# Rotary rotation in a differential attention layer: partner halves by transfers inside SBUF, normalisation on ScalarE, weights waited for in parts

## The diff under test

- The rows of queries and keys are ordered on the host so that each block of 32 partitions holds one half of four heads, and its partner half is the neighbouring block of 32. Tables, biases and the mask of the next stage (`own_four_halves`, one more constant of the whole program) follow that order.
- ScalarE takes the product out of PSUM with the bias (`plain`, a ring of four). SyncE issues four transfers of 32 partitions x 2 KB for every round, from `plain` to `swapped`. VectorE multiplies both by their tables and adds them, two rounds behind for the swapped part. The permutation products are gone.
- ScalarE normalises the tiles. TensorE waits for queries' and keys' weights and biases apart from the rest, and has four PSUM buffers for its products in place of two.

```diff
-                for dst, src in ((wqk, "a1_wqk"), (bqk, "a1_bqk"), (trig, "rope_half"), (partner, "partner"), (wv, "a1_wv")):
-                    sp.dma_start(dst[:], D[src]).then_inc(weights_in, 16)
-                sp.dma_start(bv[:], D["a1_bv"].partition_broadcast(P)).then_inc(weights_in, 16)
+                for dst, src in ((bqk, "a1_bqk"), (wqk, "a1_wqk")):
+                    sp.dma_start(dst[:], D[src]).then_inc(wqk_in, 16)
+                for dst, src in ((trig, "a1_rope"), (wv, "a1_wv")):
+                    sp.dma_start(dst[:], D[src]).then_inc(rest_in, 16)
+                sp.dma_start(bv[:], D["a1_bv"].partition_broadcast(P)).then_inc(rest_in, 16)
+                for n in range(rounds):
+                    sp.wait_ge(plain_ready, n + 1)
+                    if n >= RING:
+                        sp.wait_ge(crossed_ready, n - RING + 1)
+                    for q in range(4):
+                        sp.dma_start(swapped[32 * q:32 * q + 32, n % RING], plain[32 * (q ^ 1):32 * (q ^ 1) + 32, n % RING]).then_inc(swapped_in[n % RING], 16)
...
+                def go_straight(n):
+                    dve.wait_ge(plain_ready, n + 1)
+                    if n >= RING:
+                        dve.wait_ge(rotated, n - RING + 1)
+                    dve.tensor_tensor(images(straight[:, n % RING]), images(plain[:, n % RING]), bc(trig[:, 0].unsqueeze(1), per_image),
+                                      ALU.mult).then_inc(straight_ready, 1)
...
                 def rotate(n):
 
                     g, part = n // parts, n % parts
-                    dve.wait_ge(swapped, n + 1)
+                    dve.wait_ge(swapped_in[n % RING], 64 * (n // RING + 1))
+                    if n >= 2:
+                        dve.wait_ge(rotated, n - 1)
+                    dve.tensor_tensor(images(crossed[:, n % 2]), images(swapped[:, n % RING]), bc(trig[:, 1].unsqueeze(1), per_image),
+                                      ALU.mult).then_inc(crossed_ready, 1)
+                    dve.wait_ge(crossed_ready, n + 1)
                     dve.wait_ge(straight_ready, n + 1)
-                    dve.tensor_tensor(qk[:, part, g * BANK:(g + 1) * BANK], pX[n % 2][:], straight[:, n % 3], ALU.add).then_inc(rotated, 1)
+                    dve.tensor_tensor(qk[:, part, g * BANK:(g + 1) * BANK], crossed[:, n % 2], straight[:, n % RING], ALU.add).then_inc(rotated, 1)
...
+                dve.wait_ge(rest_in, 48)
                 for n in range(rounds):
...
+                    go_straight(n)
                     if n % 2:
                         t = n // 2
                         dve.wait_ge(v_made, t + 1)
                         dve.tensor_tensor(v[:, t, :, 0:HD], pV[t % 2].rearrange("p (a d) -> p a d", d=HD),
                                           bv[:].rearrange("p (a d) -> p a d", d=HD), ALU.add).then_inc(v_ready, 1)
+                    if n >= 2:
+                        rotate(n - 2)
...
+                act.wait_ge(wqk_in, 32)
+                for n in range(rounds):
+                    g, part = n // parts, n % parts
+                    act.wait_ge(made, n + 1)
+                    if n >= RING:
+
+                        act.wait_ge(crossed_ready, n - RING + 1)
+                        act.wait_ge(straight_ready, n - RING + 1)
+                    act.activation(plain[:, n % RING], pQ[n % 4][:], ACT.Identity, bias=bqk[:, part // QCH, part % QCH:part % QCH + 1]).then_inc(plain_ready, 1)
+                    if g + 1 < groups:
+                        if part < 4:
+                            normalise(4 * (g + 1) + part)
+                        if 3 <= part < 7:
+                            copy_turned(4 * (g + 1) + part - 3)
...
-                    if n >= 2:
-                        pe.wait_ge(straight_ready, n - 1)
+                    if n >= 4:
+                        pe.wait_ge(plain_ready, n - 3)
...
-                    if n:
-                        swap(n - 1)
-                    if g + 1 < groups and n % 2 == 0 and part:
-                        turn(4 * (g + 1) + part // 2 - 1)
-                    if g + 1 < groups and part == parts - 1:
-                        turn(4 * (g + 1) + 3)
-                swap(rounds - 1)
+                    if g + 1 < groups and 2 <= part < 6:
+                        turn(4 * (g + 1) + part - 2)
```

More of the change, by code:

```diff
@@ L1485, in mask_keys @@
                     pool.wait_ge(scored, u - 1)
-                pool.tensor_tensor(km[:, u % 2], bc(keys(u).unsqueeze(2), [P, 2, 4, P]), bc(K["own_four"][:].unsqueeze(1).unsqueeze(3), [P, 2, 4, P]),
+                pool.tensor_tensor(km[:, u % 2], bc(keys(u).unsqueeze(2), [P, 2, 4, P]), bc(K["own_four_halves"][:].unsqueeze(1).unsqueeze(3), [P, 2, 4, P]),
                                    ALU.mult).then_inc(km_ready, 1)
@@ L1593, in diff_attention_project @@
 def diff_attention_project(nc, D, K, h, qk, v):
+    RING = 4
     with Stage(nc, "a1p") as S:
@@ L1602, in diff_attention_project @@
         bqk, bv = S.sb("bqk", [P, 2, QCH]), S.sb("bv", [P, DIM])
-        trig, partner = S.sb("trig", [P, 2, SEQ]), S.sb("partner", [P, P])
+        trig, off = S.sb("trig", [P, 2, SEQ]), S.sb("off", [P, TILES])
         xs, xT = S.sb("xs", [P, 4, DIM]), S.sb("xT", [P, KC, 2, BANK])
-        straight, crossed = S.sb("straight", [P, 3, BANK]), S.sb("crossed", [P, 2, BANK])
+        plain, swapped = S.sb("plain", [P, RING, BANK]), S.sb("swapped", [P, RING, BANK])
+        straight, crossed = S.sb("straight", [P, RING, BANK]), S.sb("crossed", [P, 2, BANK])
         pT = [S.ps(f"pT{s}", [P, KC, P]) for s in TWO]
-        pQ, pX = ([S.ps(f"{n}{s}", [P, BANK]) for s in TWO] for n in ("pQ", "pX"))
+        pQ = [S.ps(f"pQ{s}", [P, BANK]) for s in range(4)]
         pV = [S.ps(f"pV{s}", [P, DIM]) for s in TWO]
         norm = Norm(S, K, h, ready=True)
-        weights_in, v_summing = S.sem("weights_in"), S.sem("v_summing")
-        normed, turned, xT_ready, made, straight_ready, crossed_ready, swapped, rotated, v_made, v_ready = (
-            S.sem(n) for n in ("normed", "turned", "xT_ready", "made", "straight_ready", "crossed_ready", "swapped", "rotated", "v_made", "v_ready"))
+        wqk_in, rest_in, v_summing, off_ready = S.sem("wqk_in"), S.sem("rest_in"), S.sem("v_summing"), S.sem("off_ready")
+        normed, turned, xT_ready, made, plain_ready, straight_ready, crossed_ready, rotated, v_made, v_ready = (
+            S.sem(n) for n in ("normed", "turned", "xT_ready", "made", "plain_ready", "straight_ready", "crossed_ready", "rotated", "v_made", "v_ready"))
+        swapped_in = [S.sem(f"swapped_in{s}") for s in range(RING)]
         groups, parts = TOKENS // BANK, 2 * QCH
@@ L1635, in _ @@
                 dve.wait_ge(norm.rstd_ready, 1)
[L1637 to L1640, removed]
+                dve.scalar_tensor_tensor(off[:], norm.mean[:], -1.0, norm.rstd[:], ALU.mult, ALU.mult).then_inc(off_ready, 1)
+                def go_straight(n):
[4 more added lines that the diff above has]
+                                      ALU.mult).then_inc(straight_ready, 1)
@@ L1646, in rotate @@
+                    dve.wait_ge(crossed_ready, n + 1)
                     dve.wait_ge(straight_ready, n + 1)
-                    dve.tensor_tensor(qk[:, part, g * BANK:(g + 1) * BANK], pX[n % 2][:], straight[:, n % 3], ALU.add).then_inc(rotated, 1)
-                for t in range(4):
-                    normalise(t)
-                dve.wait_ge(weights_in, 96)
+                    dve.tensor_tensor(qk[:, part, g * BANK:(g + 1) * BANK], crossed[:, n % 2], straight[:, n % RING], ALU.add).then_inc(rotated, 1)
@@ L1652, in _ @@
+                dve.wait_ge(rest_in, 48)
                 for n in range(rounds):
-                    g, part = n // parts, n % parts
-                    bias = bqk[:, part // QCH, part % QCH:part % QCH + 1]
-                    dve.wait_ge(made, n + 1)
-                    if n >= 2:
-                        dve.wait_ge(swapped, n - 1)
-                    dve.scalar_tensor_tensor(images(crossed[:, n % 2]), images(pQ[n % 2]), bias, bc(trig[:, 1].unsqueeze(1), per_image),
-                                             ALU.add, ALU.mult).then_inc(crossed_ready, 1)
@@ L1660, in _ @@
[L1660 to L1663, removed]
-                    if n:
-                        rotate(n - 1)
-                    if g + 1 < groups and n % 2:
-                        normalise(4 * (g + 1) + part // 2)
+                    go_straight(n)
@@ L1672, in _ @@
                                           bv[:].rearrange("p (a d) -> p a d", d=HD), ALU.add).then_inc(v_ready, 1)
+                    if n >= 2:
+                        rotate(n - 2)
+                rotate(rounds - 2)
                 rotate(rounds - 1)
@@ L1676, in _, with normalise, copy_turned @@
             def _(act):
-                for t in range(TILES):
+                def normalise(t):
+                    if t >= 4:
+                        act.wait_ge(turned, t - 3)
```

(26 more changed lines are left out.)

## What the kernel has to compute

```python
def _apply_rope(x, cos, sin):
    half = x.shape[-1] // 2
    x1, x2 = (x[..., :half], x[..., half:])
    return jnp.concatenate([x1 * cos - x2 * sin, x1 * sin + x2 * cos], axis=-1)
...
x = _layernorm(x)                                # over the 256 channels, no affine
q = (x @ Wq.T + bq).reshape(B, S, H, 2 * hd)     # hd = 16, Wq is 512 x 256; k likewise
v = (x @ Wv.T + bv).reshape(B, S, H, hd)
q1, q2 = _apply_rope(q[..., :hd]), _apply_rope(q[..., hd:])
```

## The kernel as it stood

| what | value |
|---|---|
| time of the kernel, median of 3 | 2287.78 us |
| the profiled execution: its own time, its span | 2282.8 us, 2281.0 us |
| TensorE, VectorE, ScalarE, GpSimd busy over the span | 88%, 51%, 38%, 27% |
| stretch 633 to 659 us (inside the rounds): TensorE, VectorE, ScalarE busy | 24.42, 18.23, 1.53 of 26 us |
| its granted TensorE clock and DMA share | 1.00, 0.00 |
| VectorE's normalisation of a 128x256 tile | 0.42 us |
| a ScalarE activation 128x512 from PSUM with a bias (another stage) | 0.69 us |
| the six loads of the stage, from issue to landing | 4.1 to 4.9 us |

### One profiled run, no edit

One profiled execution on the slowest core, in us unless ns is written; L12 is line 12 of the kernel. 1 busy time (PEld: TensorE's weight loads), 2 busy tenths in 40 slices (PEclk: granted clock), 3 DMA queues, 4 the chain that ended last, 5 costly groups with the idle time before them and its releaser, 6 DMA issues. The chain is left out here.

```text
span 2281.0 us, 38438 instructions
## 1 busy us (share of the span) xinstructions
PE 1999.1 (88%) x15050; PEld 1628.1 (71%) x15080; DVE 1159.4 (51%) x2206; ACT 878.1 (38%) x1756; POOL 619.8 (27%) x467
## 2 busy tenths in 40 slices
PE   7876989997698886797987999998999999799978
PEld 6456877986344654473866989997889998746867
DVE  2245761654476868655643343435444443544435
ACT  0322354543102552134054444433435555445323
POOL 0003326004103760004402221110454444334320
PEclk9997899999799996599868999998899999897589
DMA  4188363222200110000002010002333332200001
GB/s 142 52 246 234 124 241 113 70 66 81 69 0 17 36 31 0 16 1 13 8 1 75 19 37 18 0 0 72 127 113 119 118 121 68 83 0 1 1 14 38
DMA packets 81565, 147.51 MB, mean 65 GB/s; under 512 B 15355, under 2 KB 57730, under 8 KB 77314
## 3 DMA queue, kind: packets, MB, share of 16 engines
q1 hardware_dynamic: 75266, 128.59, 17.7%
q0 software_dynamic: 6144, 16.79, 2.3%
HBM read 92.90 MB, written 47.97 MB: 62 GB/s over the span
## 5 line engine op out<-in xcount | busy, mean ns | idle before, releaser
L698 DVE TENSOR_TENSOR a2m_hid_lo<-a2m_act_out,a2m_hid_hi 128x512 fp32r<-128x512 f32 x128 | 88.4, 751 | 172.7 <-ACT a2m_hid_hi L686 172.7
L681 ACT ACTIVATE a2m_act_out<-a2m_pH,a2m_b_now 128x512 f32<-128x512 f32 x128 | 86.9, 689 | 200.0 <-PE a2m_pH L577 195.3
L575 PE MATMUL a2m_pY<-a2m_w_hi,a2m_hid_hi 128*128 128x256 f32 x512 | 145.2, 284 | 0.6
L577 PE MATMUL a2m_pY<-a2m_w_hi,a2m_hid_lo 128*128 128x256 f32 x512 | 144.9, 283 | 0.0
L576 PE MATMUL a2m_pY<-a2m_w_lo,a2m_hid_hi 128*128 128x256 f32 x512 | 144.9, 283 | 0.0
L575 PE MATMUL a2m_pH<-a2m_x_hi,a2m_w_hi 128*128 128x512 f32 x256 | 100.7, 393 | 16.6 <-POOL a2m_w_lo L634 16.6
L3276 ACT ACTIVATE se_act_out<-se_pH,se_b 128x320 f32<-128x320 f32 x128 | 67.5, 528 | 104.7 <-PE se_pH L577 104.7
L575 PEld LDWEIGHTS a2m_pY<-a2m_w_hi,a2m_hid_hi 128*128 128x128 f32 x512 | 98.1, 192 | 3.7 <-issue 3.0
L576 PE MATMUL a2m_pH<-a2m_x_lo,a2m_w_hi 128*128 128x512 f32 x256 | 100.4, 392 | 0.0
L632 POOL TENSOR_TENSOR a2m_w_hi<-a2m_w,all_one 128x2048 fp32r<-128x2048 f32 x8 | 28.8, 3600 | 263.1 <-PE a2m_pY L577 222.9
L577 PE MATMUL a2m_pH<-a2m_x_hi,a2m_w_lo 128*128 128x512 f32 x256 | 100.1, 391 | 0.0
(11 more groups left out here) (680 smaller groups left out, 5507.9 us busy)
## 6 DMA issues: line engine op xcount, KB each, us to landing
a_rel_dram<-a0p_rel SPq DMA_DIRECT2D x128, 128.0 KB, 2.4
f_w<-in_f_w SPq DMA_DIRECT2D x16, 1024.0 KB, 6.2
a0m_base<-a_rel_dram SPq DMA_DIRECT2D x64, 128.0 KB, 3.5
a0m_rel<-a_rel_dram SPq DMA_DIRECT2D x16, 512.0 KB, 4.7
f0w_w<-in_f_w SPq DMA_DIRECT2D x2, 4096.0 KB, 18.5
a2m_w<-in_a_w SPq DMA_DIRECT2D x8, 1024.0 KB, 4.9
tok_xt<-in_tok_x SPq DMA_DIRECT2D x16, 384.0 KB, 3.0
f_x_slots<-f2a_zero SPq DMA_DIRECT2D x8, 640.0 KB, 8.2
```

Of the source, the lines that this page charges most:

```text
L575: pe.matmul(out, a[0], b[0], start=n == 0, stop=False)
L577: mm = pe.matmul(out, a[1], b[0], start=False, stop=n == last)
L681: act.activation(act_out[:, n], pH[n][:], func, bias=b1_now[:, s, n:n + 1]).then_inc(pre_taken[n], 1)
L698: dve.tensor_tensor(hid_lo[:, g % 2, n], act_out[:, n], hid_hi[:, g % 2, n].bitcast(F32), ALU.subtract).then_inc(low_made[n], 1)
```

## On the chip

New time over old: 0.9925, so faster.

The changed kernel takes 2272.19 us (median of 3 runs, 2268.45 to 2309.27) against 2287.78 us before (2286.36 to 2288.24). The ratio is 0.9925, with a 95% interval of 0.9896 to 0.9954. By the medians the change saves 15.6 us, by the ratio 17 us.

A forecast was written before the change was run, and what follows sets the result against it. TensorE bounds the stage before, VectorE or SyncE after: the stage was to end at 689 or 695 us against 715, saving 24 us less 0.5 us for a constant, giving 2264 us, range 2256 to 2276 us.

The forecast's parts named there:

- one more constant: At the program's start: loading it was to lose 0.5 us of the 24 us saved.
- TensorE bounds the stage before: In the rounds before the change: TensorE busy 24.42 of 26 us at full clock, 3.37 us a round.
- taking the permutation products off it: In the 32 rounds: 0.86 us less each, 27.5 us off TensorE, leaving about 2.3 us a round.
- the pace of the new bound: In the changed rounds: three engines come close, VectorE or SyncE sets the pace; stage ends at 689 or 695 us.
- VectorE's pace: In the changed rounds: if VectorE sets the pace, the stage ends at 610 + 77 + 2 = 689 us.
- SyncE's pace: In the changed rounds: four transfers, 2.4 us, with waits up to 2.6; stage ends at 610 + 82 + 3 = 695 us.
- VectorE's round: In each changed round: two products at about 0.70 us, adds of 0.68 and 0.2, with gaps about 2.4 us.
- the start: At the stage's start: first rounds perhaps 1.5 us earlier, TensorE not waiting for the last load; first result taken at 610 us.
- The rival mechanism, transfers that land one after another: In the rounds: transfers landing singly at 1.9 us, 243 us in place of 108, about 2423 us; chance of slower 0.07.

## Looking back

### Why the prediction was right in direction, and 8 us too hopeful

The prediction was 2264 us with a range of 2256 to 2276; the kernel took 2272.19 us. It expected 24 us saved, less 0.5 for one more constant, and 15.6 were. The rounds below are the stage's 32 blocks of work, one 128x512 product each, timed from the first query product to the next stage's first operation.

**Right: TensorE bounds the stage before, and taking the permutation products off it makes the kernel faster.** This is the main cause of the outcome. The prediction gave those products 27.5 us. With a product of the same size put back into each round of the changed kernel, and nothing else, the time was 2288.91 us, 1.0011 of the kernel before (0.9990 to 1.0032), and the rounds took 107.3 us against 89.4 with the change and 108.2 before. So with TensorE loaded as before, what else the change does in the rounds is worth 0.9 us of the 18.8.

**Mis-sized: the pace of the new bound.** The prediction gave two ends for the stage, 689 us with VectorE's pace and 695 us with that of SyncE, the engine that issues the transfers, and forecast a value between them (24 us saved is an end of the rounds near 691). SyncE's pace was the true one. Its four issues a round at 0.64 us make 2.56 us, 82 us for 128 issues, as the prediction had priced them; the error was to take a middle between it and an engine that was not close. From the first issue (614.48 us) to the end of the rounds (699.61) the trace has 85.1 us, and the prediction's sum for SyncE has 82 + 3 = 85. The rounds ended 8.6 us later than 691: 4 of it is the middle in place of SyncE's 695, and 4.5 is the first issue at 614.5 us in place of 610, of which 3.4 had arisen before the stage and 1.1 at its start. That SyncE's issuing is the bound was shown by changing the number of issues. With twice the issues for the same bytes the rounds took 171.0 us and the kernel 2349.52 us; with half the issues they took 81.2 us and the kernel 2259.89 us. With only the deeper buffers that the latter needs, they took 90.3 us. So 8 of the 27.5 us that TensorE gave up are held back by SyncE. The kernel with half the issues waits for no transfer on VectorE, and TensorE is busy 72.92 of the 80 us between 613 and 693 us.

The Trainium skill, "Perfetto Trace Analysis", section "What 'DMA-bound' means", lists a solid queue of the issuing engine as a bound of its own, beside the DMA engines. This trace agrees, with a solid queue at a DMA share of 0.45. The same section says that large descriptors are what matters there. The runs here differ: sixteen rows of 2 KB, thirty-two rows of 2 KB and thirty-two rows of 4 KB all took 0.59 us to issue, so here the number of instructions counted.

**Mis-sized: VectorE's round.** The prediction put it at 2.4 us by adding durations and gaps. In the last rounds of the kernel with half the issues VectorE runs freely, and starts stand 0.60 to 0.61 us apart behind an operation of 0.69 us, and 0.72 where the next needs its result; a round is about 2.1 us. The timeline there:

```profile
686.04 0.69 DVE L1657 TENSOR_TENSOR a1p_straight<-a1p_plain,a1p_trig 128x512 f32<-128x512 f32 x1
686.64 0.42 DVE L1678 TENSOR_TENSOR a1h_v<-a1p_pV,a1p_bv 128x256 f32<-128x256 f32 x1
686.97 0.68 DVE L1666 TENSOR_TENSOR a1p_crossed<-a1p_swapped,a1p_trig 128x512 f32<-128x512 f32 x1
687.69 0.69 DVE L1670 TENSOR_TENSOR a1h_qk<-a1p_crossed,a1p_straight 128x512 f32<-128x512 f32 x1
688.30 0.68 DVE L1666 TENSOR_TENSOR a1p_crossed<-a1p_swapped,a1p_trig 128x512 f32<-128x512 f32 x1
```

The sum is 0.60 + 0.33 / 2 + 0.72 + 0.61 = 2.1 us. This is also why VectorE did not join SyncE as a bound.

**Mis-sized: the start.** The prediction took 1.5 us from waiting for the first two loads alone. From the stage's first load to the first product the traces show 9.35 us before and 8.91 after, so 0.4 us was gained. In the kernel before, TensorE's transposes of the first tiles waited for the last load:

```profile
604.41 2.34 PE L1692 MATMUL a1p_pT<-all_ident,a1p_xs 128*128 128x128 f32 x8 [19.66 <-DMA a1p_bv<-in_a_bv]
```

They started 6.5 us after the stage's first load. With the change but the normalisation back on VectorE they start 5.2 us after it, waiting only for the normalised tiles, and the first product comes at 8.1 us. So waiting for the loads in parts gives 1.2 us, and ScalarE's slower normalisation (2.07 us for four tiles against 1.58), with its copies queued behind it, takes 0.8 back.

**The rest.** The stage is 19.2 us shorter in the profiled executions and the spans differ by 14.5. Of the difference 3.4 us arose before the stage. A kernel with deeper buffers and the same program up to the stage started it 4.0 us sooner than the changed one, so executions can differ by that much; but three more kernels with that same program started it at 600.8 to 602.3 us, against 597.9 in the one profile before the change, so chance is not shown either. The constant's own load delays the last load of the first stage by 0.5 us (4.04 against 3.56 us); loaded alone in the kernel before it gave a ratio of 1.0013 (0.9989 to 1.0036), too wide to show it.

Behind the stage 1.3 us went, a term that the prediction put at nothing. Of this, 0.6 us lies in the next stage, which took 122.9 us from the start of its first mask operation to that of its last before, and 123.5 after. TensorE enters it after 15.2 us without work, and the granted clock in its first 4.6 us is 0.50 (the level of 1.2 GHz), where it was 1.00 (2.4 GHz) before the change. The sixteen products that its first reduction waits for took 1.99 us in place of 1.09, and the reduction starts 4.0 us into the stage in place of 3.1. These products, before and after:

```profile
717.34 1.09 PE L1516 MATMUL a1m_pS<-a1m_km,a1h_qk 64*64 64x256 f32 x16 [1.34 <-POOL a1m_km L1486]
```

```profile
701.55 1.99 PE L1516 MATMUL a1m_pS<-a1m_km,a1h_qk 64*64 64x256 f32 x16 [0.92 <-POOL a1m_km L1486]
```

The other 0.7 us stays open. The time behind the stage was 1565.6 us before and 1566.9 after, and between 1565.0 and 1568.4 us in the profiles of the other kernels, that with half the issues left aside.

**The rival mechanism, transfers that land one after another,** did not occur: a landing took 2.0 us in the median at one issue every 0.64 us, so about three were under way at once. The Trainium skill, "DMA: Bandwidth & Descriptors", section "Anatomy of one DMA — SWDGE (gpsimd) path", gives a fixed cost of about 2 us for a transfer issued through GpSimd; these, issued through SyncE, take 2.0 us for 64 KB and 2.3 us for 128 KB.

### What to carry to other kernels

When work moves from a compute engine to transfers, count the instructions that issue them and multiply by the distance between issues in the trace, not by bytes: here 0.64 us each was the new pace, for transfers of 32 partitions and of 16. Where one candidate for the new bound is priced from rows with gaps and another from summed durations, price both from start to start and take the slowest; don't take a middle. Joining two rounds' transfers in one instruction, with buffers to match, gave back 8.2 of the 8.7 us between what TensorE was spared (27.5) and what the rounds had gained (18.8). When a change leaves TensorE idle at the end of a stage, look at the granted clock at the start of the next one.

### What the runs showed of the hardware that was not expected

- The time to issue a transfer inside SBUF from SyncE was 0.590 us for 32 partitions x 2 KB, 0.589 us for 16 x 2 KB, and 0.591 us for 32 x 4 KB. The stage's loads from HBM took 0.33 to 0.49 us to issue, the 1 MB one 0.43 us.
- Two float32 operations of 128x512 on VectorE with records of 0.69 us start 0.60 us apart when the second doesn't need the first, and 0.72 to 0.73 us apart when it does.
- ScalarE needs 0.59 us for a 128x256 tile with a scale and a bias for each partition, where VectorE needs 0.42 us; four in a row took 2.07 and 1.58 us.
- The time at which one and the same program reached the stage differed by up to 5 us between executions (597.3 to 602.3 us).
- After TensorE had stood idle for 15.2 us, and also after 5.5 us (with the product put back), the granted clock in the next stage's first 4.6 us was 0.50; after 1.3 us in the kernel before it was 1.00.
